# Maximum search of a sparse attention: two of sixteen row tiles take a path through ScalarE and POOL

**Trace summary.** How to read it: one execution, slowest core, us unless ns; L and a number is a source line. 1 busy time by engine, 2 the same in 40 slices (tenths; PEclk the granted TensorE clock), 3 DMA queues, 4 the chain that set the end, 5 groups by cost and what they waited for, 6 DMA issues and landing times.

```text
span 1806.5 us, 27933 instructions
## 1 busy us (share of the span) xinstructions
PE 1543.9 (85%) x8114; PEld 844.8 (47%) x8114; DVE 1205.5 (67%) x3035; ACT 1009.7 (56%) x1344; POOL 301.0 (17%) x314
## 2 busy tenths in 40 slices
PE   2789999997659999999997699987788889989989
PEld 1342222223335532222224445433666777458878
DVE  3659999998867749999998878755222342642211
ACT  1338888885326668888885266723222264333343
POOL 1460000002423452000001224411111000111100
PEclk7889999998989989999998899988888999989999
DMA  9431111130321121211131011110232302004410
GB/s 237 166 114 36 44 44 36 52 88 19 122 74 52 53 58 36 50 38 46 42 87 50 29 43 54 39 53 0 87 97 95 111 21 76 0 24 148 148 41 32
DMA packets 91781, 119.12 MB, mean 66 GB/s; under 512 B 21346, under 2 KB 77378, under 8 KB 91204
## 3 DMA queue, kind: packets, MB, share of 16 engines
q1 hardware_dynamic: 88644, 117.73, 21.8%
q0 software_dynamic: 3072, 0.66, 0.4%
HBM read 93.54 MB, written 24.78 MB: 66 GB/s over the span
## 4 chain that ended last, share of the span: by engine, by line
PE 42%; DVE 32%; issue 14%; ACT 4%; DMA 4%; POOL 2%; SPq 2%; PEld 1%; DVEq 0%; ACTq 0%; POOLq 0%; PEldq 0%
DVE work_area L1039 22%; PE psum L1725 6%; PE psum L1784 6%; PE psum L1733 4%; PE psum L1695 4%; PE psum L1599 3%; PE psum L1747 3%; PE psum L1622 3%; PE psum L1611 3%; PE psum L1454 2%; DVE big_area L1039 2%; DMA work_area<-k_parts 2%; PE psum L1776 2%; DVE work_area L1113 1%; ACT big_area L780 1%
## 5 line engine op out<-in xcount | busy, mean ns | idle before, releaser
L1039 DVE CUSTOM_DVE_ANT_0 work_area<-psum,work_area 128x1024 f32<-128x1024 f32 x512 | 589.2, 1220 | 17.6 <-PE psum L1501 8.8
L714 ACT ACTIVATE work_area<-psum 128x1024 f32<-128x1024 f32 x512 | 510.4, 1026 | 86.2 <-DVE big_area L1039 34.4
L1501 PE MATMUL psum<-work_area 96*128 96x512 bf16 x1024 | 311.3, 386 | 47.7 <-DVE big_area L1039 7.2
L1491 PE MATMUL psum<-work_area 96*128 96x512 bf16 x1024 | 309.6, 385 | 12.2 <-DMA work_area<-q_parts 6.1
L732 ACT ACTIVATE work_area<-psum 128x614 f32<-128x614 f32 x256 | 163.8, 681 | 80.7 <-PE psum L1611 80.4
L1501 PEld LDWEIGHTS psum<-work_area 96*128 96x128 bf16 x1024 | 64.2, 98 | 267.3 <-DVE big_area L1039 250.2
L1491 PEld LDWEIGHTS psum<-work_area 96*128 96x128 bf16 x1024 | 89.8, 98 | 160.0 <-ACT work_area L714 57.7
L594 POOL DMA_INDIRECT heads_out<-work_area x96 | 98.7, 1028 | 148.5 <-DVE work_area L1197 127.5
L1725 PE MATMUL psum<-xn,work_area 128*128 128x257 f32 x512 | 118.4, 390 | 4.9 <-ACT work_area L798 4.9
L1168 DVE TENSOR_SCALAR big_area<-iota,rank 128x308 bf16<-128x308 f16 x512 | 121.8, 313 | 0.0
L1695 PE MATMUL psum<-slots_T,work_area 128*128 128x512 f32 x256 | 117.6, 604 | 3.1 <-ACT work_area L776 3.1
(11 more groups left out here) (228 smaller groups left out, 1996.7 us busy)
## 6 DMA issues: line engine op xcount, KB each, us to landing
work_area<-in_L_ffn_w_dram SPq DMA_DIRECT2D x32, 1024.0 KB, 5.3
work_area<-q_parts SPq DMA_DIRECT2D x192, 64.0 KB
k_parts<-work_area SPq DMA_DIRECT2D x24, 384.0 KB, 3.3
work_area<-k_parts SPq DMA_DIRECT2D x32, 192.8 KB
q_parts<-work_area SPq DMA_DIRECT2D x16, 384.0 KB, 2.5
big_area<-q_parts SPq DMA_DIRECT2D x16, 384.0 KB, 7.0
work_area<-k_parts SPq DMA_DIRECT2D x32, 192.0 KB
work_area<-k_parts SPq DMA_DIRECT2D x32, 128.5 KB
```

Source lines behind the costliest of these rows:

```text
L714: s.activation(SC[:, t % 4], PS[:, 2 * (n % 2):2 * (n % 2) + 2].rearrange("p a n -> p (a n)"), ACT.Relu).then_inc(relu_done, 1)
L1039: v.tensor_tensor_reduce(SC[:, t % 4], PS[:, 4 + 2 * (t % 2):6 + 2 * (t % 2)].rearrange("p a n -> p (a n)"), SC[:, t % 4], 1.0, -3.0e38, A ...
L1491: last = mm(PS[:, 2 * (n % 2) + k], QS1[par][0:TERMS, t * P:(t + 1) * P], KS[par][0:TERMS, k * 512:(k + 1) * 512], start=True, stop=True)
L1501: last = mm(PS[:, 4 + 2 * (t % 2) + k], QS1[par][0:TERMS, t * P:(t + 1) * P], KS[par][0:TERMS, K1 + k * 512:K1 + (k + 1) * 512], start=Tru ...
```

**Starting point.**

| what | value |
|---|---|
| time, median of 3 | 1809.83 us (1804.84 to 1811.01) |
| profiled execution: time / span | 1808.19 us / 1806.5 us |
| VectorE's passes, L1039 | x512, 589.2 us busy, 17.6 us idle before them |
| ScalarE's relus, L714 | x512, 510.4 us busy, 86.2 us idle before them |
| base matmuls, L1501 | x1024, 311.3 us busy |
| weight loads of L1501, wait for L1039 | 250.2 us |
| first and last pass of VectorE in the search | 129.2 and 964.1 us |
| busy in 336 to 354 us | PE 16.39, DVE 17.88, ACT 15.59, POOL 0.00 us of 18 |

**Reference program.**

```python
# attention with B, L, D = 2, 2048, 256; H = 16 heads of DH = 16; U = 307
scores = jnp.einsum('bhqd,bhkd->bhqk', q, k) * scale
sparsity = scores.max(axis=-1) - scores.mean(axis=-1)      # one value for each query row
_, top_idx = jax.lax.top_k(sparsity, U)
q_sel = jnp.take_along_axis(q, top_idx[..., None], axis=2)
attn = jax.nn.softmax(jnp.einsum('bhud,bhkd->bhuk', q_sel, k) * scale, axis=-1)
out = jnp.zeros_like(q).at[bi, hi, top_idx].set(jnp.einsum('bhuk,bhkd->bhud', attn, v))
# then the output projection, a residual, and a soft mixture of experts
```

**Patch.** Tiles 2 and 10 of each head are "pooled". ScalarE copies their base scores from PSUM to an SBUF buffer XB (after the relu of the next tile); POOL adds the relu (1024 elements), subtracts the second half of the sums from the first (512), and clips that at zero (512); VectorE then takes one pass over 512 elements, placed after the pass five tiles later. Base matmuls two tiles on wait for the copy instead of VectorE's pass, and a relu four tiles on waits for POOL's sum. The output bias is added in sixteen small steps, for each batch in its own search.

```diff
+    POOLED = (2, 10)
+    NR = NT - len(POOLED)
+    searched = lambda t: sum(k not in POOLED for k in range(t + 1))
+    left = lambda t, k: searched(t - k) if t >= k else searched(t - k + NT) - NR
...
+        XB = Area(work, 4 * HALF + 2 * G * D).take([2, HALF // 2])
+        XBf = XB.rearrange("p a n -> p (a n)")
...
 # POOL
+            def maxima(b):
+                def output_bias(tiles):
+                    if 0 in tiles:
+                        g.tensor_tensor(boG[:], boB[:], modR[:, b, 0], ALU.mult).then_inc(boG_ready, 1)
+                        pool.wait_ge(boG_ready, b + 1)
+                    for t in tiles:
+                        last = g.tensor_tensor(X[:, b, t], X[:, b, t], boG[:], ALU.add)
+                    if NT - 1 in tiles:
+                        last.then_inc(x_biased, 1)
+                def pooled(i, par, k):
+                    n = par * 2 + k
+                    pool.wait_ge(relu_done, b * (H * 17) + i * 34 + (par * 17 + POOLED[k] + 3))
+                    pool.wait_ge(share_ready, b * (H * 2) + i * 4 + (n + 1))
+                    pool.sem_inc(pool_held, 1)
+                    g.tensor_tensor(XBf, XBf, SC[:, POOLED[k] % 4], ALU.add).then_inc(share_summed, 1)
+                    pool.wait_ge(share_summed, b * (H * 2) + i * 4 + (n + 1))
+                    g.tensor_tensor(XB[:, 0], XB[:, 0], XB[:, 1], ALU.subtract).then_inc(share_apart, 1)
+                    pool.wait_ge(share_apart, b * (H * 2) + i * 4 + (n + 1))
+                    pool.sem_inc(pool_held, 1)
+                    g.tensor_scalar(XB[:, 0], XB[:, 0], 0.0, None, ALU.max).then_inc(share_rest, 1)
...
 # ScalarE
+                def copy_base(i, par, t):
+                    n = par * 2 + POOLED.index(t)
+                    act.wait_ge(base_ready, b * (H * NT) + i * 32 + (par * NT + t + 1 + 2 * NT))
+                    act.wait_ge(share_max, b * (H * 2) + i * 4 + (n + 1))
+                    s.activation(XBf, PS[:, 4 + 2 * (t % 2):6 + 2 * (t % 2)].rearrange("p a n -> p (a n)"), ACT.Identity).then_inc(share_ready, 1)
...
-                                act.wait_ge(max_done, b * (H * NT) + i * 32 + (par * NT + t + 1))
+                                act.wait_ge(max_done, b * (H * NR) + i * (2 * NR) + (par * NR + left(t, 4) + 4))
+                                if t - 4 in POOLED:
+                                    act.wait_ge(share_summed, b * (H * 2) + i * 4 + (par * 2 + POOLED.index(t - 4) + 1))
                                 s.activation(SC[:, t % 4], PS[:, 2 * (n % 2):2 * (n % 2) + 2].rearrange("p a n -> p (a n)"), ACT.Relu).then_inc(relu_done, 1)
+                                if t - 1 in POOLED:
+                                    copy_base(i, par, t - 1)
...
 # VectorE
+                def pooled_maximum(i, par, t):
+                    dve.wait_ge(share_rest, b * (H * 2) + i * 4 + par * 2 + POOLED.index(t) + 1)
+                    v.tensor_tensor_reduce(XB[:, 0], XB[:, 0], XB[:, 1], 1.0, -3.0e38, ALU.add, ALU.max, SMX[:, i * 2 + par, t:t + 1]).then_inc(share_max, 1)
                 for h in range(H):
                     for t in range(NT):
-                        row_maximum(h // 2, h % 2, t)
+                        if t not in POOLED:
+                            row_maximum(h // 2, h % 2, t)
+                        if t - 5 in POOLED:
+                            pooled_maximum(h // 2, h % 2, t - 5)
...
 # TensorE
                 def first_half(i, par, t):
-                    pe.wait_ge(max_done, b * (H * NT) + i * 32 + (par * NT + t + 3))
+                    if t - 2 in POOLED:
+                        pe.wait_ge(share_ready, b * (H * 2) + i * 4 + (par * 2 + POOLED.index(t - 2) + 1))
+                    else:
+                        pe.wait_ge(max_done, b * (H * NR) + i * (2 * NR) + (par * NR + left(t, 2) + 4))
```

More of the change, by code:

```diff
@@ L293, in adaln_block @@
         diff_ready, base_ready, relu_done, max_done = sem("diff_ready"), sem("base_ready"), sem("relu_done"), sem("max_done")
+        share_ready, share_summed, share_max = sem("share_ready"), sem("share_summed"), sem("share_max")
+        share_apart, share_rest = sem("share_apart"), sem("share_rest")
         sp_ready, spT_ready, cnt_ready, tot_ready = sem("sp_ready"), sem("spT_ready"), sem("cnt_ready"), sem("tot_ready")
@@ L541, in value_bias @@
                 g.tensor_tensor(V[:, tt, :, 0:DH], V[:, tt, :, 0:DH], bvB[:].rearrange("p (h d) -> p h d", h=H), ALU.add).then_inc(v_done, 1)
[L543 to L548, removed]
+            def maxima(b):
[18 more added lines that the diff above has]
+                    g.tensor_scalar(XB[:, 0], XB[:, 0], 0.0, None, ALU.max).then_inc(share_rest, 1)
+                for n in range(4):
+                    pooled(0, n // 2, n % 2)
+                    output_bias(range(4 * n, 4 * n + 4))
+                with pool.Fori(1, PAIRS) as i:
+                    for n in range(4):
+                        pooled(i, n // 2, n % 2)
             def shifts(b):
@@ L639, in _ @@
                 normalised(1, k)
+            maxima(0)
             shifts(0)
@@ L648, in _ @@
             attend(0)
-            for b in reversed(range(B)):
-                output_bias(b)
+            maxima(1)
             shifts(1)
@@ L1050, in add_heads @@
                 if isinstance(i, int) and t == 0:
-                    dve.wait_ge(x_biased, B)
+                    dve.wait_ge(x_biased, b + 1)
                 dve.wait_ge(wo_ready, b * NT + i * 2 + (t + 1))
@@ L1092, in select @@
                 dve.wait_ge(relu_done, (b + 1) * (H * 17) + 2)
-                dve.wait_ge(max_done, (b + 1) * (H * NT) + 4)
+                dve.wait_ge(max_done, (b + 1) * (H * NR) + 4)
+                dve.wait_ge(share_max, (b + 1) * (H * 2) + 1)
                 v.tensor_scalar(negmax[:].rearrange("p t h -> p h t"), SMX, -1.0, None, ALU.mult)
@@ L1398, in _ @@
             pe.sem_inc(p_used, 2)
+            pe.sem_inc(share_max, 1)
             pe.sem_inc(aoT_ready, 4)
```

**Forecast.** VectorE was taken to set the pace in the two searches, with the new order making it wait: 0.7 + 0.75 + 0.3 - 0.53 = 1.2 us lost per pooled tile, 64 of them, 78 us, so 1888 us, range 1855 to 1912.

**Outcome.** The kernel now needs 7.5% more time.

| | before | after |
|---|---|---|
| time, median | 1810.52 us (10 runs) | 1943.27 us (9 runs, 1937.38 to 1952.67) |
| ratio | 1 | 1.0748, 95% interval 1.0722 to 1.0774 |
| span of the profiled execution | 1806.5 us | 1939.0 us |
| mean granted TensorE clock | 0.940 | 0.918 |

The change makes the kernel 133 us slower; 1888 us were forecast. One execution in what follows, of 1932.70 us in experiment 3, ran over 1.5% longer than the others of its kernel at a lower granted clock; it is in the median given there but not in the ratio.

What follows compares the result with a forecast made beforehand.

Steps and rivals of the forecast that it cites:

- 0.53 us saved: VectorE, each pooled tile: 1.14 us removed, a pass over 512 elements of about 0.61 us added.
- the three stands: VectorE waits around a pooled tile: 0.7 us for tile 3's PSUM pair, 0.75 behind the copy, 0.3 behind POOL's add.
- POOL's two later steps: POOL's steps after its add, about 1.3 us each: end near 7, before pass 7 does, and cost nothing.
- the moved bias additions: The bias additions of POOL: claimed to lie off the path.
- no engine is overfull: Search, per head: ScalarE's 18 x 0.92 = 16.6 us stays under VectorE's 17.2.
- the sum for a pooled tile: VectorE in the searches: 0.7 + 0.75 + 0.3 - 0.53 = 1.2 us lost for each pooled tile.
- 0.61 us for a pair of matmuls: TensorE in the searches: the base matmuls of a tile take 0.61 us once their PSUM pair is free.
- 78: Whole kernel: 1.2 us lost at each of 64 pooled tiles, 78 us.
- The way to the other side: Rival: TensorE and ScalarE run far enough ahead to hide the waits, 34 us gained, 1776 us; faster given 0.06.

Runs made afterwards that it cites:

- experiment 3: The changed kernel with SBUF slots of its own for the relu of a pooled tile: 1899.23 us, ratio 1.0495 to the kernel before.

**Why the prediction was wrong, and where it was right.**

**The main cause.** The change takes 64 passes of 1.145 us from VectorE and gives back 64 of 0.62, but the passes left can't follow one another. VectorE's idle time before its full passes rose from 17.6 to 164.1 us. Around a pooled tile (one of the two in a head that take the path through ScalarE and POOL) it stands idle three times, for 0.97, 0.81 and 0.46 us, against 0.53 us saved: 64 x 1.71 = 109 us of the 133. Most of it comes from TensorE's fixed order, in which the base matmuls of a tile stand behind difference matmuls that wait for a relu, and that relu stands behind the new copy or behind POOL's sum. With the base matmuls ahead of the differences, and all the work of the change kept, the kernel took 1845.4 us in place of 1943.3; the same turn in the kernel before gave 1805.2 us against 1807.6, so the gain belongs to the change. Of these 98 us some 27 came back through TensorE's clock, as the run with useless matmuls below has it, and the other 70 or so through the order itself.

**Right: the direction and the mechanism.** The prediction counted 0.7, 0.75 and 0.3 us for the three stands, and the trace has them in the same three places, behind the same instructions. It put POOL's two later steps and the moved bias additions at nothing: POOL's steps and these additions run beside the kernel before, with nobody waiting for them, took 1809.0 us against 1809.3. It counted 0.53 us saved for a tile, and the trace has 1.145 - 0.62. That no engine is overfull held for busy time. It gave ScalarE 16.6 us a head without its waits for POOL's sum, two of 0.82 us, and without the small copy of the means (see the last paragraph).

**Wrong: the size of the stands.** The step that failed is the sum for a pooled tile: the three stands come to 2.24 us, not 1.75. Of the first the prediction made 0.7 us, hardly more than the 0.61 us of the matmuls themselves. In the trace the next pass could have started at 340.61 us; the matmuls start at 340.75, take 0.60 us, and VectorE starts at 341.57, so the two handoffs add 0.14 and 0.22 us, and the stand costs 0.97. The difference is 0.27 us for the first gap, 0.06 for the second and 0.16 for the third, 64 x 0.49 = 31 us. Behind the second and third the same handoffs stand again, but how much of these two differences is theirs wasn't measured apart.

**Wrong: a term was left out, TensorE's clock.** The prediction took 0.61 us for a pair of matmuls throughout. The granted clock was 0.99 over the searches before, and fell to 0.93 and 0.94 after: behind some of its new stands the engine runs at 1.2 GHz for a while, a pair takes 1.06 us, and a stand of 0.77 us becomes 1.59. With 256 useless matmuls in the idle time the clock was 1.00 and 0.99 and the kernel took 1915.8 us, 27.5 less. Together, 78 + 31 + 24 makes the 133 us measured, the last term being what is left over and close to the 27.5 us of that run. A count over all tiles comes out near it too: 146.5 us more idle time before the passes, 64 x 0.26 = 17 us for the overlap of passes that the idle time leaves out, less the 34 us saved, is 130 us.

The Trainium skill, "TensorE: Matmul & The Clock Gate", section "A second HAM failure mode: psum-queue depth-cycling", tells of a kernel whose matmul groups are parted by small idle times as PSUM banks are cycled, and whose clock goes to and fro between two levels. The trace of the changed kernel agrees, with 0.74 and 1.00 in windows of 20 us beside each other; the kernel before cycles through the same banks with TensorE busy for 18.16 of 20 us, and there the clock stays at 1.00.

**The way to the other side** that was named, other engines far enough ahead to hide the waits, did not come about, for the reason given with it: the pair of banks of the tile after a pooled one can't be free before the pass ahead of it ends, and the first stand was 0.97 us in every kernel in which the half-length pass stayed where it was. With that pass moved into the stand, and the base matmuls first, the kernel took 1835.0 us, where 1805 had been expected. Its trace shows a chain that goes through ScalarE's relus and copies (27%) and POOL's sums (24%), with a wait of ScalarE of 0.82 us for each sum; VectorE no longer sets the pace. So POOL's load disturbs nobody, but the time until its sum is there counts. A kernel with both the moved pass and separate slots for the pooled relus was not tried, so what keeps it 27 us over the kernel before is read from the trace and not shown by a run. Separate slots alone took the changed kernel to 1899.2 us.

**What to carry to other kernels.**

Where an engine is busy without a break because its inputs come in rotation through few buffers, a unit of work taken from it can turn into a stand unless the next buffer is free earlier too: count the stands from the release of the buffer, with the handoffs at both ends. When a helper's work is put in front of a queue in fixed order, look at what else stands behind that queue; here the order of two matmul groups was worth 98 of 133 us, 27 of them through the clock. And a stand of TensorE can have a price beside itself, in the clock of the matmuls that come after it.

**What the runs showed of the hardware.**

- More matmuls made the kernel faster: 256 repeated ones took 27.5 us off, and the granted clock rose with them (0.93 to 1.00 from 140 to 440 us).
- A handoff through PSUM cost 0.06 us from the end of VectorE's pass (340.69 us) to TensorE's start (340.75), which is 0.14 us after the next pass could have started, and 0.22 us from the end of the matmuls to VectorE's start. VectorE's own 1.22 us passes start 1.145 us apart in a row.
- POOL's float32 steps over 1024 and 512 elements (2353 and 1270 ns) did not lengthen VectorE's pass over PSUM and SBUF (1222 ns against 1220). The half-length pass, with two inputs in SBUF, has a median of 686 ns and a longest of 1053 (mean 713: 64 x 0.027, under 2 us of this kernel). The Trainium skill, "GPSIMD Engine Reference", section "1. Specifications", names contention with VectorE's instructions that have two SBUF inputs. The trace agrees in part: six of the 64 took 0.90 to 1.05 us, and these six are the ones that ran beside POOL's bias additions; but in the kernel with base first eight ran beside such additions, and seven of them took 0.69 us and one 0.89.
- The clip of 512 elements took POOL 1484 ns, more than the subtraction of as many (1270 ns), though it has one tensor input and not two.
